# Seven block products in place of eight: gate and up projections of an MLP and an FFN on one Trainium2 core

## The chip, the core and the metric

The kernel runs on one core of a Trainium2 chip. A core has TensorE (PE in the profile; matmuls and transposes, results into PSUM), VectorE (DVE), ScalarE (ACT), GpSimd (POOL; it reads and writes SBUF only), SyncE (SP, which here issues every DMA) and 16 DMA engines between device memory and SBUF. Each engine follows its own instruction list in order and waits on semaphores. The metric is the time of one execution on the device in microseconds.

## What is computed

A block of a sequence model over x of 4 batches x 1024 tokens x 512 features, all float32:

```python
x = x + attn_block(layernorm(x))       # retention, 8 heads, chunked; then an MLP:
#   residual = x1 + o @ o_w
#   h  = rmsnorm(residual) * mlp_norm_w
#   gate, y = split(h @ gate_w)        # gate_w: 512 x 2816, so 1408 + 1408 columns
#   out = residual + (silu(gate) * y) @ down_w
x = x + ffn(layernorm(x))
#   h = silu(x @ w_gate) * (x @ w_up)  # 2048 hidden columns
#   h = in each group of 4 neighbouring columns keep the 2 of largest magnitude
#   out = h @ w_down
```

Weights and activations of every large product are split in two parts, `hi` (rounded to the matmul format) and `lo` (the rest), and each product is the sum of three matmuls, hi*hi + hi*lo + lo*hi (`mm3`, lines 345 to 347).

## The kernel before

The tokens go through three stages, one after the other.

*Attention.* 32 steps of 128 tokens (`step`, one per engine; step t is batch t % 4, chunk t // 4). A step projects Q, K, V and the gate, does one chunk of retention (`update_state` in the steps before 28), normalises, and projects out. TensorE's order in a step is written out by hand: Q and K, the transposes of the step before (`onT_turn`, L1051), V, the output projection of the step before, transposes of q and k, gate products, scores, and so on. The end of a step is a chain: ScalarE's squares, VectorE's `tensor_reduce` (L823), GpSimd's `head_scalars` (`ome`, then `ors`, L547), VectorE's multiplication by `ors` (L832), TensorE's `onT_turn`.

*MLP.* 8 tiles of 512 tokens, `tile2`. For each of 11 blocks of 128 hidden columns, `up2` makes gate and up, each 4 matmul triples of [128 weights] x [512 tokens] into one PSUM bank; ScalarE applies silu, VectorE multiplies (L901), ScalarE and VectorE split the product into hi and lo (L673, L904), and `down2_add` multiplies it back to 512 features, accumulating over the 11 blocks in 4 banks. All weights of the stage lie in SBUF, split once while the first tile runs. GpSimd adds the two residuals of a tile in one pass (`residual`, L567).

*FFN.* Two halves of 1024 hidden columns, each over the 8 tiles (`tile3`): the half's weights lie in SBUF, the partial sums of the first half go through device memory. Hidden columns come in sets of 4 x 128, so that the four members of a group lie in four tiles; `compare` (L962, with small adds at L967 to L979) counts wins between the four magnitudes, `zero_losers` (L983) clears the two smaller.

```python
def mm3(pe, dst, lh, ll, rh, rl, start, stop):
    pe.matmul(dst, lh, rh, start=start, stop=False)
    pe.matmul(dst, lh, rl, start=False, stop=False)
    return pe.matmul(dst, ll, rh, start=False, stop=stop)
```

Of the kernel before, what the change touches and what calls it, by code (L numbers as in the profile page):

```python
# [18 lines left out]
F32 = mybir.dt.float32  # L20
F32R = mybir.dt.float32r
# [13 lines left out]
FT = INTER // P  # L35
TOK = 512
SUB = TOK // P
TILES = B * L // TOK
HID = 2048
HALVES = 2  # L40
SETS = HID // HALVES // (4 * P)
# [4 lines left out]
NP2 = FT + (FT + 1) // 2  # L46
NP3 = 6 * SETS
KEPT = NP3
# [4 lines left out]
COS, SIN, DEC, GAM, MASK, IDN, NCONST = 0, 512, 1024, 1040, 1552, 1680, 1808  # L53


def build_program(nc, x, attn_norm_w, q_w, k_w, v_w, g_w, o_w, gnorm_w, mlp_norm_w, gate_w, down_w,
                  f_gate_w, f_up_w, f_down_w, consts, out):
    x_rows = x.rearrange("b (c p) d -> (b c) p d", p=P)
    x_tiles = x.rearrange("b (t s p) d -> (b t) p s d", s=SUB, p=P)
    out_tiles = out.rearrange("b (t s p) d -> (b t) p s d", s=SUB, p=P)  # L60
    x2_dram = nc.dram_tensor("x2_dram", (B * L, D), F32, kind="Internal").ap()
    y_dram = nc.dram_tensor("y_dram", (B * L, D), F32, kind="Internal").ap()
    z_dram = nc.dram_tensor("z_dram", (B * L, D), F32, kind="Internal").ap()
    xTh_dram, xTl_dram = (nc.dram_tensor(n, (TILES, P, KC * TOK), F32, kind="Internal").ap()
                          for n in ("xTh_dram", "xTl_dram"))
    x2_rows = x2_dram.rearrange("(n p) d -> n p d", p=P)
    tiles_of = lambda a: a.rearrange("(t s p) d -> t p s d", s=SUB, p=P)
    x2_tiles, y_tiles, z_tiles = tiles_of(x2_dram), tiles_of(y_dram), tiles_of(z_dram)

    with ExitStack() as ctx:  # L70
# [12 lines left out]
        ssq = sb(ctx, "ssq", [P, SUB])  # L83
        sme = sb(ctx, "sme", [P, SUB])
        srs = sb(ctx, "srs", [P, SUB])
        st3 = sb(ctx, "st3", [P, SUB, 6])
        mv3 = sb(ctx, "mv3", [P, SUB, 2])
        ve3 = sb(ctx, "ve3", [P, SUB])
        rs3 = sb(ctx, "rs3", [P, SUB])
        pool_c = sb(ctx, "pool_c", [P, 3, 8])  # L90
        warm = sb(ctx, "warm", [P, 1])
        ident = idn[:]

        Wh = sb(ctx, "Wh", [P, KEPT, PIECE], F32R)
        Wl = sb(ctx, "Wl", [P, KEPT, PIECE], F32R)

        with ExitStack() as c1:
            tab = sb(c1, "tab", [P, IDN])  # L100
            sb(c1, "hT_gap", [P, 48])
# [3 lines left out]
            qk = sb(c1, "qk", [P, 2 * H, DK])  # L105
            state = sb(c1, "state", [P, B, PAIRS * DV])
            qT = sb(c1, "qT", [P, PAIRS, P])
            v = sb(c1, "v", [P, H, DV])
            sg = sb(c1, "sg", [P, H, DV])
            sc = sb(c1, "sc", [P, H, P])  # L110
            rs = sb(c1, "rs", [P, 2 * H, DK])
            rc = sb(c1, "rc", [P, 2 * H, DK])
            x1 = sb(c1, "x1", [P, 2, D])
            onTh = sb(c1, "onTh", [P, H, P], F32R)
            onTl = sb(c1, "onTl", [P, H, P], F32R)
            W1h = sb(c1, "W1h", [P, NP1 - KEPT, PIECE], F32R)
            W1l = sb(c1, "W1l", [P, NP1 - KEPT, PIECE], F32R)
# [12 lines left out]
        x2t = sb(ctx, "x2t", [P, SUB, D])  # L130
        h2 = sb(ctx, "h2", [P, SUB, D])
        res = sb(ctx, "res", [P, SUB, D])
        h2Th = sb(ctx, "h2Th", [P, KC, TOK], F32R)
        h2Tl = sb(ctx, "h2Tl", [P, KC, TOK], F32R)
        sg2 = sb(ctx, "sg2", [P, 2, TOK])
        with ExitStack() as c2:
            W2h = sb(c2, "W2h", [P, 2 * (NP2 - KEPT) - FT % 2, PIECE // 2], F32R)
            W2l = sb(c2, "W2l", [P, 2 * (NP2 - KEPT) - FT % 2, PIECE // 2], F32R)
            u2 = sb(c2, "u2", [P, 2, TOK])
            u2h = sb(c2, "u2h", [P, 2, TOK], F32R)  # L140
            u2l = sb(c2, "u2l", [P, 2, TOK], F32R)
        with ExitStack() as c3:

            hh = sb(c3, "hh", [P, 4, TOK])
            ab = sb(c3, "ab", [P, 4, TOK])
            cmp = sb(c3, "cmp", [P, 6, TOK], BF16)
            win = sb(c3, "win", [P, 4, TOK], BF16)
            u3h = sb(c3, "u3h", [P, 4, TOK], F32R)
            u3l = sb(c3, "u3l", [P, 4, TOK], F32R)


# [49 lines left out]
        x2t_in = sem("x2t_in")  # L201
        xres_in = sem("xres_in")
        res_ok = sem("res_ok")
        ssq_ok = sem("ssq_ok")
        sme_ok = sem("sme_ok")
        srs_ok = sem("srs_ok")
        h2_ok = sem("h2_ok")
        h2T_ps = sem("h2T_ps")
        h2T_hi = sem("h2T_hi")
        h2T_lo = sem("h2T_lo")  # L210
        up2_ps = sem("up2_ps")
        sg2_ok = sem("sg2_ok")
        u2_ok = sem("u2_ok")
        u2_hi = sem("u2_hi")
        u2_lo = sem("u2_lo")
        down2 = sem("down2")
        y_ok = sem("y_ok")
        y_out = sem("y_out")

        yt_in = sem("yt_in")  # L220
        st3_ok = sem("st3_ok")
        mv3_ok = sem("mv3_ok")
        ve3_ok = sem("ve3_ok")
        rs3_ok = sem("rs3_ok")
        xn_ok = sem("xn_ok")
        up3_ps = sem("up3_ps")
        sg3_ok = sem("sg3_ok")
        hh_ok = sem("hh_ok")
# [5 lines left out]
        u3_hi = sem("u3_hi")  # L234
        u3_lo = sem("u3_lo")
        down3 = sem("down3")
        xT_out = sem("xT_out")
        xT_in = sem("xT_in")
        acc_in = sem("acc_in")
        acc_ok = sem("acc_ok")  # L240
        acc_out = sem("acc_out")


        def place(phase, at, lo, width):

            if at < KEPT:
                return Wh[:, at, lo:lo + width], Wl[:, at, lo:lo + width]
            two = (W1h, W1l) if phase == 1 else (W2h, W2l)
            if phase == 1:
                return tuple(w[:, at - KEPT, lo:lo + width] for w in two)  # L250
            half, lo = 2 * (at - KEPT) + lo // 512, lo % 512
            if width <= 512:
                return tuple(w[:, half, lo:lo + width] for w in two)
            return tuple(w[:, half:half + 2].rearrange("p a n -> p (a n)") for w in two)

        def rows2(w, j, cols=slice(None)):
            return w.rearrange("(a p) n -> p a n", p=P)[:, 2 * j:2 * j + 2, cols]

        def pieces():


            for w, first in ((q_w, Q0), (k_w, K0)):
                for j in range(2):
                    yield [(0, rows2(w, j))], [(512 * a, 512, 2 * j + a) for a in range(2)], 1, first + j
            for w, first in ((v_w, V0), (g_w, G0)):
                for kc in range(KC):
                    yield ([(0, w.rearrange("(a p) n -> p a n", p=P)[:, kc:kc + 1, :])],
                           [(0, 1024, kc)], 1, first + kc)
            for j in range(4):
                yield [(0, rows2(o_w, j))], [(0, 1024, 2 * KC)], 1, O0 + j  # L270
            gate = gate_w.rearrange("(a p) n -> p a n", p=P)
            down = down_w.rearrange("(f p) n -> p f n", p=P)
            for f in range(FT):
                yield ([(512 * g, gate[:, :, g * INTER + f * P:g * INTER + f * P + P]) for g in range(2)],
                       [(P * kc, P, KC + kc) for kc in range(KC)], 2, f)
                if f % 2 or f == FT - 1:
                    n = f % 2 + 1
                    yield [(0, down[:, f + 1 - n:f + 1, :])], [(0, 512 * n, None)], 2, FT + f // 2
            fdown = f_down_w.rearrange("(g p r) n -> g p r n", p=P, r=4)
            for half in range(HALVES):  # L280
                for s in range(SETS):
                    c0 = (half * SETS + s) * 512
                    for w, k in ((f_gate_w, 0), (f_up_w, 2)):
                        for j in range(2):
                            yield [(0, rows2(w, j, slice(c0, c0 + 512)))], "group", 3, 4 * s + k + j
                for s in range(SETS):
                    for j in range(2):
                        yield ([(0, fdown[half * SETS + s][:, 2 * j:2 * j + 2, :])],
                               [(0, 1024, None)], 3, 4 * SETS + 2 * s + j)

        PIECES = list(pieces())
        ENDS = [NP1, NP1 + NP2, NP1 + NP2 + NP3, NP1 + NP2 + 2 * NP3]
        assert len(PIECES) == ENDS[-1]
        loads_before = [sum(len(PIECES[m][0]) for m in range(n + 1) if m % SLOTS == n % SLOTS)
                        for n in range(len(PIECES))]
# [6 lines left out]
        def load_pieces(eng, first, end):  # L302
            for n in range(first, end):
                need(eng, w_lo, n - SLOTS + 1)
                for col, src in PIECES[n][0]:
                    width = src.shape[1] * src.shape[2]
                    dst = stage[:, n % SLOTS, col:col + width].rearrange("p (a n) -> p a n", a=src.shape[1])
                    eng.dma_start(dst, src).then_inc(staged[n % SLOTS], 16)

        def split_pieces(eng, first, end, hi):  # L310

            for n in range(first, end):
                loads, parts, phase, at = PIECES[n]
# [4 lines left out]
                if parts == "group":  # L318

                    for a in range(2):  # L320
                        src = raw[:, 512 * a:512 * a + 512].rearrange("p (g r) -> p r g", r=4)
                        dh, dl = (w.rearrange("p (r g) -> p r g", r=4) for w in place(phase, at, 512 * a, 512))
                        if hi:
                            ins = eng.copy(dh, src)
                        else:
                            ins = eng.tensor_tensor(dl, src, dh.bitcast(F32), ALU.subtract)
# [987 lines left out]
```

## Time and profile before

| | |
|---|---|
| median of three runs | 2765.11 us (2764.97 to 2765.68) |
| the profiled execution | 2765.84 us, span in the profile 2764.0 us |
| TensorE busy | 2737.8 us, 99% of the span, 13664 matmuls |
| VectorE / ScalarE / GpSimd busy | 1291.6 / 713.2 / 175.8 us |
| moved by DMA | 148.77 MB, mean 54 GB/s |

The span runs from the first to the last instruction that the profiler records; the execution's own time holds a little more. Matmuls are pipelined, so the recorded length of one (389 ns) overlaps its neighbours; the distance from one start to the next is what a further one costs.

### The profile page before, as it was taken

What the parts mean: (1) busy time and instruction counts of PE and PEld (TensorE: products, weight loads), DVE (VectorE), ACT (ScalarE), POOL (GpSimd) and SP (SyncE); (2) the same over time, 40 slices, a digit from 0 to 9 for tenths busy, and PEclk for the clock granted to TensorE, in tenths of its full rate; (3) what the DMA queues carried; (4) which work ended last, traced back from release to release, by engine and by line L of the source; (5) the groups of instructions that cost most, each with busy time, mean ns of one, the idle gap of its engine ahead of it and who ended that gap; (6) DMA issues with size and microseconds to landing.
All of it is one profiled execution on the core that took longest, in us unless ns stands there. A gap on an engine that the chain in (4) does not pass through costs nothing.

```text
span 2764.0 us, 33909 instructions
## 1 busy us (share of the span) xinstructions
PE 2737.8 (99%) x13664; PEld 2270.1 (82%) x13664; DVE 1291.6 (47%) x1847; ACT 713.2 (26%) x1184; POOL 175.8 (6%) x303
## 2 busy tenths in 40 slices
PE   7999999999999899999999999999999999999999
PEld 6888888888888788888888888888888888888887
DVE  6544544544544443222222145555555575554444
ACT  4222222222222342222222233222222242222221
POOL 1111111111111100000000000000000000000000
PEclk9999999999999999999999999999999999999999
DMA  4000000000001131101110133121222341121101
GB/s 154 16 22 17 15 23 15 15 23 15 15 23 46 39 115 46 46 0 46 46 46 0 46 106 107 46 76 76 80 86 77 116 141 64 61 81 70 61 31 46
DMA packets 71157, 148.77 MB, mean 54 GB/s; under 512 B 4928, under 2 KB 16320, under 8 KB 67008
## 3 DMA queue, kind: packets, MB, share of 16 engines
q1 hardware_dynamic: 71104, 148.01, 15.1%
q8 instruction: 40, 0.66, 0.1%
q14 instruction: 13, 0.11, 0.0%
HBM read 97.66 MB, written 50.33 MB: 54 GB/s over the span
## 4 chain that ended last, share of the span: by engine, by line
PE 97%; DVE 1%; ACT 1%; DMA 0%; issue 0%; POOL 0%; DVEq 0%; ACTq 0%; POOLq 0%
PE ps L345 30%; PE ps L347 29%; PE ps L346 29%; PE ps L1109 2%; PE ps L1096 1%; PE ps L1113 1%; PE ps L1051 1%; PE ps L1121 1%; PE ps L1086 1%; PE ps L1145 1%; PE ps L1036 0%; DVE Wl L339 0%; ACT Wh L337 0%; DMA stage<-L_attn_v_w 0%; DVE h2Tl L895 0%
## 5 line engine op out<-in xcount | busy, mean ns | idle before, releaser
L345 PE MATMUL ps<-h2Th,Wh 128*128 128x512 f32 x1728 | 672.6, 389 | 1.4 <-DVE h2Tl L895 1.1
L347 PE MATMUL ps<-h2Th,Wl 128*128 128x512 f32 x1728 | 672.3, 389 | 0.0
L346 PE MATMUL ps<-h2Tl,Wh 128*128 128x512 f32 x1728 | 672.2, 389 | 0.0
L345 PEld LDWEIGHTS ps<-h2Th,Wh 128*128 128x128 f32 x1728 | 324.4, 188 | 69.8 <-DVE h2Tl L895 2.0
L347 PEld LDWEIGHTS ps<-h2Th,Wl 128*128 128x128 f32 x1728 | 324.4, 188 | 67.4
L346 PEld LDWEIGHTS ps<-h2Tl,Wh 128*128 128x128 f32 x1728 | 324.4, 188 | 67.1
L345 PE MATMUL ps<-Wh,hTh 128*128 128x512 f32 x768 | 313.5, 408 | 4.4 <-DVE hTl L758 2.2
L347 PE MATMUL ps<-Wh,hTl 128*128 128x512 f32 x768 | 300.9, 392 | 0.0
L346 PE MATMUL ps<-Wl,hTh 128*128 128x512 f32 x768 | 300.6, 391 | 0.0
L901 DVE TENSOR_TENSOR u<-ps,sg 128x512 f32<-128x512 f32 x88 | 60.9, 692 | 410.6 <-ACT sg L669 410.5
L999 DVE TENSOR_TENSOR hh<-ps,sg 128x512 f32<-128x512 f32 x128 | 88.5, 691 | 308.1 <-ACT sg L719 308.0
L345 PE MATMUL ps<-Wh,u3h 128*128 128x512 f32 x496 | 194.3, 392 | 0.0
L347 PE MATMUL ps<-Wh,u3l 128*128 128x512 f32 x496 | 193.2, 389 | 0.0
L346 PE MATMUL ps<-Wl,u3h 128*128 128x512 f32 x496 | 193.0, 389 | 0.0
L719 ACT ACTIVATE sg<-ps 128x512 f32<-128x512 f32 x128 | 76.5, 598 | 411.6 <-PE ps L347 411.6
L345 PEld LDWEIGHTS ps<-Wh,hTh 128*128 128x128 f32 x768 | 144.8, 188 | 42.8 <-DVE Wl L339 5.1
L669 ACT ACTIVATE sg<-ps 128x512 f32<-128x512 f32 x88 | 52.6, 598 | 459.2 <-PE ps L347 459.2
L347 PEld LDWEIGHTS ps<-Wh,hTl 128*128 128x128 f32 x768 | 144.6, 188 | 31.5
L346 PEld LDWEIGHTS ps<-Wl,hTh 128*128 128x128 f32 x768 | 145.0, 189 | 26.2
L962 DVE TENSOR_TENSOR cmp<-ab 128x512 bf16<-128x512 f32 (+2 forms) x96 | 117.6, 1225 | 67.2 <-ACT ab L721 67.2
L733 ACT CAST u3h<-hh 128x512 fp32r<-128x512 f32 x124 | 68.2, 618 | 219.6 <-PE ps L347 202.0
L904 DVE TENSOR_TENSOR u2l<-u,u2h 128x512 fp32r<-128x512 f32 x88 | 85.4, 970 | 60.4 <-ACT u2h L673 60.4
(130 smaller groups left out, 3599.6 us busy)
## 6 DMA issues: line engine op xcount, KB each, us to landing
xt<-L_attn_hidden_states SPq DMA_DIRECT2D x32, 256.0 KB, 2.6
x_dram<-rc SPq DMA_DIRECT2D x32, 256.0 KB, 2.1
x2t<-x_dram SPq DMA_DIRECT2D x8, 1024.0 KB, 5.7
res<-L_attn_hidden_states SPq DMA_DIRECT2D x8, 1024.0 KB, 5.2
y_dram<-res SPq DMA_DIRECT2D x8, 1024.0 KB, 4.3
x2t<-y_dram SPq DMA_DIRECT2D x8, 1024.0 KB, 5.7
res<-y_dram SPq DMA_DIRECT2D x8, 1024.0 KB, 5.7
xTh_dram<-h2Th SPq DMA_DIRECT2D x8, 1024.0 KB, 4.0
```

What stands on the lines that cost most here:

```text
L345: pe.matmul(dst, lh, rh, start=start, stop=False)
L346: pe.matmul(dst, lh, rl, start=False, stop=False)
L347: return pe.matmul(dst, ll, rh, start=False, stop=stop)
L669: act.activation(sg2[:, f % 2], ps[:, 4 + 2 * (f % 2)], ACT.Silu).then_inc(sg2_ok, 1)
L719: act.activation(sg2[:, m % 2], ps[:, 4 + 2 * (m % 2)], ACT.Silu).then_inc(sg3_ok, 1)
L733: act.copy(to[:, m], hh[:, m]).then_inc(u3_hi, 1)
L901: dve.tensor_tensor(u2[:, f % 2], ps[:, 5 + 2 * (f % 2)], sg2[:, f % 2], ALU.mult)\
L904: dve.tensor_tensor(u2l[:, f % 2], u2[:, f % 2], u2h[:, f % 2].bitcast(F32), ALU.subtract)\
L962: dve.tensor_tensor(cmp[:, first:first + m], ab[:, 0:m], ab[:, m:m + 1].broadcast_to([P, m, TOK]), ALU.is_ge).then_inc(cmp_ok, 1)
L999: dve.tensor_tensor(hh[:, m], ps[:, 5 + 2 * (m % 2)], sg2[:, m % 2], ALU.mult)\
L1051: ins = pe.transpose(ps[:, 4 + j // 4, (j % 4) * P:(j % 4) * P + P], sc[:, slot(j)], ident)
L1109: ins = pe.matmul(o[j], sc[:, slot(j)], v[:, j], start=j < 2, stop=not cross, skip_group_check=True)
```

## The change

Gate and up products of both stages are made by Strassen's scheme in Winograd's form. The operand is a batch of 1024 tokens (a "macro" in the code; 4 for the MLP, then 4 for the FFN) cut into 2 x 2 blocks, token halves by feature halves (512 tokens x 256 features); the weights of one *unit* are a 2 x 2 of feature halves by {gate block, up block} of 128 columns. Eight block products become seven products P1 to P7 of combinations: the operand's (S1 to S4) are made once per batch by VectorE (`operands_rest`), the weights' once for all by *jobs*, and the results are put together by VectorE sums U2, U4, C22, C12, C21. There are 108 units, 11 in each MLP batch and 16 in each FFN batch; a unit is followed by a share of the down products of earlier sets (`downs_after`). The FFN is no longer halved, and no weights stay in SBUF: every unit's combinations (`WU`, two buffers) and every down tile (`WD`, three) are loaded from device memory (`load_up`, `load_down`).

A job makes the combinations of one MLP block, or of a quarter of an FFN set, on GpSimd (`job_combos`), splits them on ScalarE (`job_round`) and GpSimd (`job_rest`), and stores them (`store_job`); both parts pass through one buffer. The 11 MLP jobs run in attention steps 4 to 25 (two steps each), the 16 FFN jobs in units of the MLP (`JOB_UNITS`), where copies also bring neighbouring columns into member order. GpSimd also makes the lo parts for the down products (`rest`), and the hidden product of the second token half (`hidden2`); ScalarE copies P1 out of PSUM for each unit (`p1`). The loops over steps and tiles are written out on most engines. Cut to its core:

```diff
+C_P1, C_P6, C_P5, C_P7, C_P2, C_P3, C_P4 = range(7)
...
+SET_SIZES = [4, 4, 3] * 4 + [4] * 16
...
+UT_SLOTS, WD_SLOTS = 4, 3
+UA, UB, UC, UD, DOWN = 0, 1, 6, 7, 2
...
+def downs_after(n):
...
+    _, _, s, u = unit(n)
+    if u < 2:
+        return downs(s - 2, 1, 2 * u, 2 * u + 2) if s >= 2 and place_in_macro(s) else []
+    if s == 0:
+        return []
+    return downs(s - 1, 0) if SET_SIZES[s] == 3 else downs(s - 1, 0, 2 * u - 4, 2 * u - 2)
...
+JOB_UNITS = {0: (0, 0), 1: (0, 1), 2: (1, 0), 3: (1, 1), 4: (2, 0), 5: (2, 1), 7: (3, 0), 8: (3, 1)}
...
         @block.sync
...
+            def store_job(job, piece):
+                sp.wait_ge(job_lo, 5 * job + (5 if piece else 2))
+                first, end = (4, 7) if piece else (0, 4)
+                s, r = divmod(job - JOBS2, 4)
+                for part in range(2):
+                    made = job_buffers(job)[1 + part].bitcast(F32)
+                    up = made[:, 0:(end - first) * COMBO]
+                    if job < JOBS2:
+                        sp.dma_start(wu_dram[job][:, part, first:end].rearrange("p c j n -> p (c j n)"), up)\
+                            .then_inc(job_out, 16)
+                    else:
+                        for m in range(4):
+                            sp.dma_start(wu_dram[JOBS2 + 4 * s + m][:, part, first:end, r // 2, 64 * (r % 2):64 * (r % 2) + 64],
+                                         up.rearrange("p (c m g) -> p c m g", m=4, g=64)[:, :, m]).then_inc(job_out, 16)
...
         @block.gpsimd
...
+            def job_combos(job):
+                raw = job_buffers(job)[0]
+                pool.wait_ge(scaled if job < JOBS2 else raw_in, (4 if job < JOBS2 else 64) * (job + 1))
+                pool.tensor_tensor(raw[:, C_P5], raw[:, RAW_U1], raw[:, C_P1], ALU.subtract).then_inc(combo_ok, 1)
+                pool.tensor_tensor(raw[:, C_P7], raw[:, C_P3], raw[:, RAW_U1], ALU.subtract).then_inc(combo_ok, 1)
...
+            for t in range(1, STEPS):
+                job, piece = step_job(t)
+                if piece == 1:
+                    job_rest(job, 0)
+                if t + 1 < STEPS:
+                    norm_scalars(t + 1)
+                if piece == 0:
+                    job_combos(job)
+                if piece == 1:
+                    job_rest(job, 1)
+                if t == STEPS - 2:
+                    xn_scalars(0)
                 head_scalars(t)
...
+            for n in range(UNITS):
...
+                for k in downs_after(n):
+                    rest(k)
+                if piece == 0:
+                    job_combos(job)
+                if piece is not None:
+                    job_rest(job, piece)
...
+                hidden2(n)
...
         @block.scalar
...
+            def job_round(job, piece):
...
+                act.wait_ge(combo_ok, 4 * job + 4)
+                need(act, job_out, job_stored(job, piece - 1))
+                act.copy(dst, src).then_inc(job_hi, 1)
...
+            for n in range(UNITS):
...
+                act.wait_ge(prod_ps, 7 * n + 1)
...
+                act.copy(p1[:], ps[:, UA]).then_inc(p1_ok, 1)
+                for k in downs_after(n):
+                    hidden_round(k)
+                if u % 2 == 0:
+                    magnitudes(s - 1, u // 2)
...
+                act.activation(sg1[:], ps[:, UA], ACT.Silu).then_inc(sg1_ok, 1)
+                if piece is not None:
+                    job_round(job, piece)
...
+                act.activation(C21[:], C21[:], ACT.Silu).then_inc(sg2_ok, 1)
...
         @block.vector
...
+                dve.tensor_tensor(U2[:], ps[:, UB], p1[:], ALU.add).then_inc(sum_ok, 1)
...
+                dve.tensor_tensor(U4[:], ps[:, UC], U2[:], ALU.add).then_inc(sum_ok, 1)
...
+                need(dve, hh2_ok, n)
+                dve.tensor_tensor(C22[:], ps[:, UD], U4[:], ALU.add).then_inc(sum_ok, 1)
+                select_early(s, u)
...
+                dve.tensor_tensor(C12[:], ps[:, UB], U4[:], ALU.add).then_inc(sum_ok, 1)
+                hidden1(n)
...
+                dve.tensor_tensor(C21[:], ps[:, UD], U2[:], ALU.add).then_inc(sum_ok, 1)
+                select_late(s, u)
...
         @block.tensor
...
+            def product(n, c, bank, start, stop):
+                for j in range(2):
+                    ins = mm3(pe, ps[:, bank], WU[:, n % 2, 0, c, j], WU[:, n % 2, 1, c, j], XCh[:, c, j], XCl[:, c, j],
+                              start and j == 0, stop and j == 1)
+                ins.then_inc(prod_ps, 1)
...
+                product(n, C_P1, UA, True, True)
...
+                product(n, C_P6, UB, True, True)
...
+                product(n, C_P5, UC, True, True)
...
+                product(n, C_P7, UD, True, True)
+                pe.wait_ge(p1_ok, n + 1)
+                product(n, C_P2, UA, False, True)
+                pe.wait_ge(sum_ok, 5 * n + 1)
...
+                product(n, C_P3, UB, True, True)
+                pe.wait_ge(sum_ok, 5 * n + 3)
+                product(n, C_P4, UD, False, True)
```

## Rows read from the trace of the kernel before

**Rows 1.** The page: part 1 (busy us, share, count), part 4 (chain).

```profile
PE 2737.8 (99%) x13664; PEld 2270.1 (82%) x13664; DVE 1291.6 (47%) x1847; ACT 713.2 (26%) x1184; POOL 175.8 (6%) x303
...
PE 97%; DVE 1%; ACT 1%; DMA 0%; issue 0%; POOL 0%; DVEq 0%; ACTq 0%; POOLq 0%
```

**Rows 2.** Stretches: length, busy us by engine, PE clock, DMA share, GB/s.

```profile
0.00:100.00 100.00, 85.56 (x470) 68.34 (x471) 62.00 (x73) 39.02 (x52) 11.73 (x35) 1.00 0.33 112
935.00:1000.00 65.00, 58.01 (x286) 47.59 (x285) 30.60 (x51) 30.36 (x62) 7.64 (x5) 0.92 0.42 130
948.00:954.00 6.00, 0.39 (x8) 0.20 (x4) 3.60 (x4) 2.61 (x5) 1.84 (x2) 0.71 0.67 245
954.00:960.00 6.00, 5.42 (x16) 4.37 (x17) 2.94 (x6) 4.55 (x13) 0.76 (x2) 0.50 0.27 105
2700.00:2764.00 64.00, 60.39 (x267) 49.69 (x265) 31.25 (x49) 12.00 (x20) 0.00 (x0) 0.99 0.14 50
```

**Rows 3.** The page's costliest groups: busy us, mean ns, idle before.

```profile
L345 PE MATMUL ps<-h2Th,Wh 128*128 128x512 f32 x1728 | 672.6, 389 | 1.4 <-DVE h2Tl L895 1.1
```

**Rows 4.** Timeline of TensorE in the MLP: start us, length, engine, line, operation.

```profile
1204.72 0.39 PE L345 MATMUL ps<-h2Th,Wh 128*128 128x512 f32 x1
...
1210.16 0.39 PE L345 MATMUL ps<-W2h,u2h 128*128 128x512 f32 x1
```

**Rows 5.** VectorE's groups by shape.

```profile
L999 DVE TENSOR_TENSOR hh<-ps,sg 128x512 f32<-128x512 f32 x128 | 88.5, 691 | 308.1 <-ACT sg L719 308.0
...
L962 DVE TENSOR_TENSOR cmp<-ab 128x512 bf16<-128x512 f32 (+2 forms) x96 | 117.6, 1225 | 67.2 <-ACT ab L721 67.2
...
L967 DVE TENSOR_TENSOR win<-cmp 128x512 bf16<-128x512 bf16 x32 | 13.6, 425 | 1.1
```

**Rows 6.** DMA: two stretches, an issue (us to landing), SP's timeline.

```profile
971.00:976.00 5.00, 5.00 (x23) 4.13 (x22) 1.39 (x2) 2.36 (x6) 0.00 (x0) 1.00 1.03 286
1748.00:1760.00 12.00, 12.00 (x58) 10.02 (x57) 8.74 (x16) 3.15 (x7) 0.00 (x0) 1.00 0.56 225
...
y_dram<-res SPq DMA_DIRECT2D x8, 1024.0 KB, 4.3
...
1009.26 0.92 SPq L308 DMA_DIRECT2D stage<-L_attn_gate_w  x2
```

**Rows 7.** GpSimd's groups by shape.

```profile
L567 POOL TENSOR_TENSOR res<-res,x2t 128x2048 f32<-128x2048 f32 x8 | 37.3, 4666 | 385.0 <-DMA res<-L_attn_hidden_states 382.1 <-ACT h L659 2.9
...
L537 POOL TENSOR_TENSOR nrm<-nrm 128x1 f32<-128x1 f32 x32 | 6.4, 199 | 2.5
```

**Rows 8.** ScalarE's groups: a copy to straight, one from strided columns.

```profile
L673 ACT CAST u2h<-u 128x512 fp32r<-128x512 f32 x88 | 54.6, 620 | 67.2 <-DVE u L901 67.2
...
L324 ACT CAST Wh<-stage 128x512 fp32r<-128x512 f32 x32 | 33.8, 1105 | 1.5 <-DMA stage<-L_ffn_w_gate 1.5
```

**Rows 9.** Timelines of GpSimd and VectorE in the MLP's second tile.

```profile
1071.63 4.61 POOL L567 TENSOR_TENSOR res<-res,x2t 128x2048 f32<-128x2048 f32 x1 [53.33 <-DMA res<-L_attn_hidden_states]
...
1071.85 4.94 DVE L904 TENSOR_TENSOR u2l<-u,u2h 128x512 fp32r<-128x512 f32 x1 [0.69 <-ACT u2h L673]
```

**Rows 10.** Timelines: a step with state update, step 30, the first MLP product.

```profile
511.91 1.65 POOL L547 TENSOR_TENSOR ors<-ome,pool_c 128x8 f32<-128x8 f32 x1
...
513.92 1.22 DVE L832 TENSOR_TENSOR sc<-sc,ors 128x1024 f32<-128x1024 f32 x1
...
515.75 1.04 PE L1051 MATMUL ps<-idn,sc 128*128 128x128 f32 x8
...
918.02 0.69 DVE L758 TENSOR_TENSOR hTl<-ps,hTh 128x512 fp32r<-128x512 f32 x1 [2.82 <-ACT hTh L592]
...
921.29 1.22 DVE L823 TENSOR_REDUCE oss<-rs 128x8 f32<-128x1024 f32 x1 [2.58 <-ACT rs L632]
...
925.83 1.09 PE L1051 MATMUL ps<-idn,sc 128*128 128x128 f32 x8
...
967.04 0.50 PE L345 MATMUL ps<-h2Th,Wh 128*128 128x512 f32 x1 [0.49 <-DVE h2Tl L895]
```

More of the change, by code:

```diff
@@ new lines, with step_job, unit_job, job_stored @@
+JOB_STEP = 4
+XN_UNITS = (5, 6, 8, 9)
+GAP = 16
+def step_job(t):
+    at = t - JOB_STEP
+    return divmod(at, 2) if 0 <= at < 2 * JOBS2 else (None, None)
+def unit_job(n):
+    macro, f, _, _ = unit(n)
+    if macro < 4 and f in JOB_UNITS:
+        q, piece = JOB_UNITS[f]
+        return JOBS2 + 4 * macro + q, piece
+    return None, None
+def job_stored(job, piece):
+    if piece < 0:
+        job, piece = job - 1, 1
+    if job < JOBS2:
+        return 96 * job + (96 if piece else 32)
+    return 96 * JOBS2 + 288 * (job - JOBS2) + (288 if piece else 128)
@@ L233, in build_program, with place @@
         kept = sem("kept")
[L234 to L244, printed above, removed]
+        def place(at, lo, width):
             if at < KEPT:
                 return Wh[:, at, lo:lo + width], Wl[:, at, lo:lo + width]
[L248 to L254, printed above, removed]
@@ L273, in pieces @@
[L273 to L289, printed above, removed]
+                yield rows2(o_w, j), [(0, 1024, 2 * KC)]
@@ new lines, in split_pieces @@
+                for col, width, norm in PIECES[n][1]:
+                    scale = norms[:, norm:norm + 1]
+                    src = raw[:, col:col + width]
+                    dh, dl = place(n, col, width)
+                    if hi:
+                        ins = eng.activation(dh, src, ACT.Copy, scale=scale)
+                    else:
+                        ins = eng.scalar_tensor_tensor(out=dl, in0=src, scalar=scale, in1=dh.bitcast(F32),
+                                                       op0=ALU.mult, op1=ALU.subtract)
@@ new lines, in add_input @@
+            def add_input(macro, half):
+                pool.wait_ge(res_in[half], 16 * (macro + 1))
+                pool.wait_ge(xr_in, 16 * (2 * macro + half + 1))
+                for s in range(SUB):
+                    pool.tensor_tensor(res[:, half, s], res[:, half, s],
+                                       raw2[:, 2 * s:2 * s + 2].rearrange("p a n -> p (a n)"), ALU.add)\
+                        .then_inc(res_sum, 1)
+            for n in range(UNITS):
+                macro, f, _, _ = unit(n)
+                job, piece = unit_job(n)
+                for k in downs_after(n):
+                    rest(k)
+                if piece == 0:
+                    job_combos(job)
+                if piece is not None:
+                    job_rest(job, piece)
+                if macro < 4 and f in SUM_UNITS:
+                    add_input(macro, SUM_UNITS[f])
+                hidden2(n)
+                if f == XN_UNITS[1] and macro < MACROS - 1:
+                    xn_scalars(macro + 1)
+                if n + 1 in MACRO_FIRST and n + 1 < UNITS:
+                    for k in sum(downs_between(macro), []):
+                        rest(k)
@@ L582, in _ @@
+            for k in downs(SETS - 2, 1) + downs(SETS - 1, 0) + downs(SETS - 1, 1):
+                rest(k)
         @block.scalar
@@ L811, in step @@
                     make_x1(t + 1)
+                if last:
+                    xn_scale(0, 0, BSUB)
                 dve.wait_ge(s_ps, t + 1)
```

1214 lines of the change are left out of this document (621 added, 593 removed).

## The prediction

> **What bounds the kernel now.** I read the page's parts 1 and 4 first: TensorE is busy for 2737.8 of 2764.0 us, so only 26.2 us of the span are anything else, and 97% of the chain that ended last is TensorE's own work [rows 1]. The stretches show where the 26.2 us lie: 14.4 us in the first 100 us, 3.6 us in the last 64, and nearly all of the rest where the attention gives way to the MLP [rows 2]. So the time falls only when TensorE gets less to do, and it rises wherever another engine stops hiding behind it. The groups give the amount: gate and up products of both halves are 3 x 1728 matmuls of 128x512 [rows 3]. Their 389 ns overlap; the price of one is the pitch. In the timeline, 24 matmuls lie between 1204.72 and 1210.16 us, so one costs 5.44 / 24 = 0.2267 us [rows 4].
>
> **What is removed.** A unit (one gate block and one up block over 1024 tokens) took 2 x 4 x 2 x 3 = 48 matmuls and takes 7 x 2 x 3 = 42. There are 44 units in the MLP and 64 in the FFN: 108 x 6 = 648 matmuls fewer, 648 x 0.2267 = 146.9 us. The pitch doesn't change: still 128 weights by 512 moving columns. Transposes (256 of the normalised rows) and down products keep their number. TensorE's waits that are already satisfied cost nothing: none shows between the up and down products above. Base: 2764.0 - 146.9 = 2617.1 us. The rest is what no longer hides.
>
> **A unit with its two down products** is 42 + 24 matmuls, 15.0 us; one without, 9.5 us. VectorE now does five sums and one product of 128x512 at 0.69 us. In the FFN it also selects, per 512 tokens: compares 117.6 / 32 = 3.7 us, six passes at 0.42 and one of twice their width at no more than the 0.69 of a full pass, four products at 0.69, together 9.7 us, twice in four units [rows 5]. Adding up down sums (8 x 0.69 in four units), 22 operand passes and at most 24 norm passes in sixteen units, that is 4.1 + 4.8 + 1.4 + 1.0 + 1.0 = 12.3 us at most, of 15.0. The tightest link is C22: the sum of P7 is ready at about 6.5 us into the unit, and P4, which accumulates on P7's bank, starts at 8.2. So VectorE fits, with 1.7 us to spare there. In the first unit of an FFN batch there are no down products, and selection of the last set of the batch before holds C12 until 11.7 us where P6 of the next unit would start at 10.9: about 1 us in each of three batches, 3 us.
>
> **Between batches** 32 transposes, 16 ScalarE copies and 22 VectorE passes make the next operands. From the first transposes, VectorE's eighteenth pass (S3 of the second half, which gates P1) comes 14.2 us later; six down products and transposes cover 15 us. I cost it at nothing; without that cover it would be 7 times some 14 us.
>
> **Loads.** Per unit 1.8 MB of combinations and two down tiles of 0.5 MB are streamed. Large rows moved 225 GB/s at 0.56 of the engines, 402 GB/s at full [rows 6]: 7.2 us of 15. Two buffers leave each some 14 us to be late. Hidden.
>
> **The jobs** are the new work that I don't expect to hide. Each makes seven combinations of 256 columns and their high and low parts. Eleven run in attention steps 4 to 25; sixteen run inside MLP units, four per batch, in unit pairs (0,1), (2,3), (4,5), (7,8), and each is a serial chain over four engines, whose next raw load waits for it:
> - GpSimd's four combinations. A 2048-element pass takes 4.67 us and a 1-element pass 0.20, so 2.2 ns an element: 256 in 0.75 us, 512 in 1.3 [rows 7]. 3.2 us.
> - ScalarE's reordering copy of 1024: the strided 512 costs 1.1 us against 0.62 straight [rows 8], so 2.0 us.
> - Two GpSimd passes of 512, strided: between 1.3 (straight) and 2.0 (the same surcharge as ScalarE's); I take 1.45, nearer the row of its own engine: 2.9 us.
> - The first store: 256-byte pieces, 256 for each DMA engine. No row shows such a store. 512-byte pieces moved 286 GB/s with the engines full, 29 ns a piece; at the large rows' rate 256 bytes would take 10 ns (lower bound); at half the 512-byte pieces' rate, 59 ns (upper). A line through 512 bytes in 29 and 2048 in 82 gives 20, a piece as dear as a 512-byte one 29; I take 24: 6.1 us, and 1.7 to land (1 MB: 4.3 us less 2.6 of moving) [rows 6]. 7.8 us.
> - ScalarE must wait for that store, then its copies of 768 and 512 and GpSimd's last pass: 5.1 us.
> - SP issues ten stores at 0.46 to 0.5 us [rows 6], 5 us, then the next raw load, 4 us.
>
> Sum 30.0 us per job. While a job is late, ScalarE stands in front of the p1 copy of the next unit (P2 waits for it), and GpSimd's product of the second token half stands behind the job's passes (C22 and so P4 wait). In the first batch, units 0 to 5 have no down products at all, since no earlier set exists: 6 x 9.5 = 57 us for three jobs. The first raw load is issued only after the last x2 row is stored, 10 us late: 10 + 30 + 30 + 21 + 3.4 = 94.4 us against 66.6 until the seventh unit's P4 ends, a loss of 28 us, in stalls of 6 us and more. TensorE did next to nothing from 948 to 954 us, and the clock granted to it from 954 to 960 was 0.50, 1.2 of its 2.4 GHz [rows 2]; for stalls as long as that I add 2 us. In the other three MLP batches the pairs last 19, 27.2, 27.2 and 30 us; the second and third job lose 2.8 us each: 17 us in all.
>
> **In the attention** a job's first low parts are placed right behind GpSimd's `ors`. GpSimd and VectorE can shut each other out: a VectorE pass with both inputs in SBUF, 0.69 us alone, started 0.22 us after a GpSimd pass and took 4.94, until that one ended [rows 9]. In a step with state update `ors` ends at 513.56, VectorE multiplies it in at 513.92 to 515.14, and TensorE needs the result at 515.75: 0.6 us to spare [rows 10]. One GpSimd pass of 1.3 us in between costs 0.7, two cost 2.0, none 0: eleven steps, 0 to 22 us; I take 8. In step 30 the statistics of the first MLP batch (16 short VectorE passes, 6.2 us) stand between 918.7 and the reduction of 921.29, and GpSimd's scalars behind them: TensorE's transposes, at 925.83, come 5 us later [rows 10]. The transition itself: before, the first MLP product starts at 967.04 [rows 10]; after, I count 18 operand passes from 951.9 us on, and P1 at 966 to 968. 1 us. The tail has one more selection than down products cover: 2 us.
>
> **Sum:** 2617.1 + 28 + 2 + 17 + 3 + 8 + 5 + 1 + 2 = 2683 us of span. The profiled execution took 2765.84 us for its span of 2764.0; the median of three, 2765.11, is 1.1 over the span, so 2684 us.
>
> **Rivals.**
> - *The jobs hide.* If pieces cost 10 to 15 ns and the raw loads come early, the chain is under the 27 us of a pair and only the first batch loses some us: 2617 + 19 (the other terms) + 1 = 2637 us. For it: large rows run at 402 GB/s. Against: the pairs of 19 us are short even then. 0.15.
> - *The small stores are dear, and the kernel is slower than before.* Each job stores 448 small pieces per engine; some 13 jobs lie where every microsecond counts (3 in the first batch, 3.3 in each other). At 59 ns, 35 more than I take, a job is 15.7 us longer: 13 x 15.7 = 204 us, 2888 us. It decides from 81 us on, that is 6.2 us a job or 14 ns a piece: at 38 ns and more the change loses. Against: 512-byte loads took 29 ns. For: nothing before stores so little at a time. 0.14. The Trainium skill, page "DMA: Bandwidth & Descriptors", section Specifications, speaks for it: below 512 bytes per transfer it says an engine reads, modifies and writes, short of line rate. No row here shows a store under that size; the norm loads under it are too short to tell.
> - *The lock binds the FFN.* If GpSimd's three passes of a unit (3.9 us) are added to VectorE's 12.3 us in full, a unit needs 16.2 us and not 15.2 with its share of transposes: 1 us x 64, 2684 + 64 = 2748 us. For it: [rows 9]. Against: sums read PSUM, and two thirds of a unit's GpSimd passes fall ahead of the selection. 0.10. The Trainium skill, "SBUF — State Buffer", section Who interferes with whom, limits the exclusion to VectorE passes with two SBUF inputs or in a two-port mode, which the five sums are not; [rows 9] is such a two-input pass.
>
> **Numbers.** My forecast has 0.61, with 2650 to 2725 as its own range. 0.2% is 5.5 us, about what a measurement here can tell from no change. Faster: 0.61 + 0.15 + 0.08 of the lock's; the same 0.02; slower 0.14. The range reaches down to the first rival and up to the lock: 2637 to 2760 us; below it lies some 0.05, above it the dear stores, 0.15.
>
> **What the profile after would show.** 4536 up matmuls at 0.227 us; no TensorE wait inside FFN units but some 1 us at batch starts; waits of P2 on ScalarE's p1 copy and of P4 on VectorE's C22 in the first MLP batch's units 3 and 5, 6 us each, with ScalarE idle on the job's stores or GpSimd's combinations; DMA near 0.9 busy in the MLP and 0.5 in the FFN; `sc` of L832's successor stretched by up to 1.3 us in every other attention step. The prediction is wrong if a 256-byte piece is far from 24 ns, if GpSimd's strided passes are far from 1.45 us, or if TensorE waits in most FFN units.

## The result and the profile after

The changed kernel takes 2722.24 us (2719.78 to 2724.37, four runs) beside 2765.22 us before: a ratio of 0.9844, interval 0.9827 to 0.9861. That is 43 us less, where 81 were forecast. The profiled execution took 2724.37 us for a span of 2722.5.

Part 1 of its page, which answers to [rows 1]:

```profile
PE 2620.6 (96%) x13016; PEld 2157.4 (79%) x13016; DVE 1544.1 (57%) x2277; ACT 768.6 (28%) x1167; POOL 862.9 (32%) x886
```

Two of its groups of instructions (count | busy, mean ns | idle time just before, and what ended it), the first to be set beside [rows 3]:

```profile
L409 PE MATMUL ps<-XCh,WU 128*128 128x512 f32 x1512 | 598.2, 396 | 64.4 <-DVE C L1197 31.2 <-ACT p L868 26.3 <-DMA WU<-wu_dram 4.4
...
L707 POOL TENSOR_TENSOR res<-res,raw 128x512 f32<-128x512 f32 x32 | 40.0, 1284 | 80.8 <-DMA raw<-L_attn_hidden_states 80.8
```

TensorE does 648 matmuls less, as worked out (3 x 1512 = 4536 up products). But 102 us of the span are no TensorE work, where 26 were [rows 1], and 64.4 of them lie ahead of the up products: 31.2 in waits for VectorE's C22, 26.3 for ScalarE's p1 copy. The stretches (length, PE busy, granted clock, DMA share, GB/s) are start, attention, transition, the four MLP batches and the FFN, and they say where:

```profile
0.00:100.00 100.00, 86.67 (x473) 1.00 0.32 110
100.00:900.00 800.00, 795.90 (x4819) 1.00 0.19 64
900.00:977.00 77.00, 67.39 (x375) 0.93 0.19 76
977.00:1165.00 188.00, 160.40 (x687) 0.95 0.76 250
1165.00:1352.00 187.00, 175.03 (x761) 0.97 0.85 283
1352.00:1538.00 186.00, 174.08 (x760) 0.97 0.86 284
1538.00:1725.00 187.00, 172.79 (x757) 0.98 0.85 282
1725.00:2460.00 735.00, 734.04 (x3286) 1.00 0.58 214
```

The FFN loses 1 us in 735. The MLP loses 28, 12, 12 and 14 us of TensorE time, and more by the clock, since busy time at half the clock counts as busy.

A finer measure is the distance from one unit's p1 copy on ScalarE to the next one's, less the unit's matmuls (42, 54 or 66 at 0.2267 us: 9.52, 12.24 or 14.96 us). By it the first MLP batch loses 34.5 us and the other three 52.6: 26.0 in their units 0 to 2, 6.2 in units 3 to 5, 20.5 in units 6 to 9. In the FFN, units inside a batch come every 14.96 us, with nothing lost but 0.8 us at each batch's start. A loss below zero, as in some rows of the table further down, means that the copy before had come late without TensorE standing for it as long. The experiments are read by these sums.

### The profile page after: what moved, and what is told of

Same layout as the page of the kernel before. It is cut to its first block and busy times, and to the rows that moved or that the text cites. A ratio compares the mean times of both kernels' runs of the same rounds, so it can differ in the third digit from the quotient of the medians.

```text
span 2722.5 us, 33700 instructions
## 1 busy us (share of the span) xinstructions
PE 2620.6 (96%) x13016; PEld 2157.4 (79%) x13016; DVE 1544.1 (57%) x2277; ACT 768.6 (28%) x1167; POOL 862.9 (32%) x886
## 5 line engine op out<-in xcount | busy, mean ns | idle before, releaser
L409 PE MATMUL ps<-XCh,WU 128*128 128x512 f32 x1512 | 598.2, 396 | 64.4 <-DVE C L1197 31.2
L410 PE MATMUL ps<-XCl,WU 128*128 128x512 f32 x1512 | 592.7, 392 | 0.0
L411 PE MATMUL ps<-XCh,WU 128*128 128x512 f32 x1512 | 592.7, 392 | 0.0
L409 PEld LDWEIGHTS ps<-XCh,WU 128*128 128x128 f32 x1512 | 286.3, 189 | 139.9 <-DVE C L1197 39.5
L692 POOL TENSOR_TENSOR UTl<-hh,UTh 128x512 fp32r<-128x512 f32 x216 | 279.2, 1315 | 229.4 <-ACT UTh L848 229.4
L409 PE MATMUL ps<-WD,UTh 128*128 128x512 f32 x864 | 340.2, 394 | 7.0 <-POOL UTl L692 3.4
L410 PE MATMUL ps<-WD,UTh 128*128 128x512 f32 x864 | 337.6, 391 | 0.0
L411 PE MATMUL ps<-WD,UTl 128*128 128x512 f32 x864 | 337.5, 391 | 0.0
L411 PEld LDWEIGHTS ps<-XCh,WU 128*128 128x128 f32 x1512 | 286.4, 189 | 60.5
L410 PEld LDWEIGHTS ps<-XCl,WU 128*128 128x128 f32 x1512 | 286.9, 190 | 58.5
L701 POOL TENSOR_TENSOR hh<-C 128x512 f32<-128x512 f32 x108 | 149.1, 1381 | 535.9 <-ACT C L880 535.9
L409 PEld LDWEIGHTS ps<-WD,UTh 128*128 128x128 f32 x864 | 163.3, 189 | 44.8 <-POOL UTl L692 9.4
L411 PEld LDWEIGHTS ps<-WD,UTl 128*128 128x128 f32 x864 | 163.1, 189 | 34.3
L410 PEld LDWEIGHTS ps<-WD,UTh 128*128 128x128 f32 x864 | 163.3, 189 | 33.2
```

Of the source, the lines that this page charges most:

```text
L409: pe.matmul(dst, lh, rh, start=start, stop=False, skip_group_check=True)
L410: pe.matmul(dst, lh, rl, start=False, stop=False, skip_group_check=True)
L411: return pe.matmul(dst, ll, rh, start=False, stop=stop, skip_group_check=True)
L692: pool.tensor_tensor(UTl[:, k % UT_SLOTS], hh[:, s % 2, m, half], UTh[:, k % UT_SLOTS].bitcast(F32), ALU.subtract).then_inc(ut_lo, 1)
L701: pool.tensor_tensor(hh[:, s % 2, u, 1], C21[:], C22[:], ALU.mult).then_inc(hh2_ok, 1)
```

## The experiments

Theory J is the one on record: the jobs' chain over four engines, to which TensorE's order is tied through the p1 copy and C22. All times below are medians, in three rounds against the kernel before; losses are those of the profiled execution.

| kernel | us | ratio to before | first batch loses | batches 2 to 4: units 0-2, 3-5, 6-9 |
|---|---|---|---|---|
| the change | 2722.24 | 0.9844 (0.9827-0.9861) | 34.5 | 26.0, 6.2, 20.5 |
| no jobs in the MLP | 2640.56 | 0.9550 (0.9534-0.9566) | 6.8 | 0.0, 0.0, 0.0 |
| raw load first | 2705.00 | 0.9780 (0.9764-0.9797) | 26.9 | 14.6, 8.3, 18.0 |
| one store for four | 2698.96 | 0.9764 (0.9748-0.9780) | 28.9 | 18.0, -1.6, 10.2 |
| GpSimd after sc | 2717.12 | 0.9827 (0.9811-0.9844) | 36.2 | 24.3, 6.7, 18.9 |
| product first | 2723.71 | 0.9856 (0.9840-0.9873) | 35.0 | 24.1, 8.2, 17.4 |
| long rows | 2671.71 | 0.9661 (0.9645-0.9677) | 23.8 | 15.1, -4.8, 3.0 |
| all orders | 2667.41 | 0.9649 (0.9633-0.9665) | 20.1 | 9.6, 0.2, 5.3 |
| residual load first | 2706.43 | 0.9788 (0.9771-0.9804) | 33.0 | 21.4, 8.1, 7.7 |
| first raw load early | 2725.53 | 0.9856 (0.9839-0.9872) | 36.8 | 22.5, 6.8, 18.0 |
| two jobs in the attention | 2654.00 | 0.9604 (0.9588-0.9620) | 8.3 | 8.2, 2.7, 4.8 |

**No jobs in the MLP.** The edit:

```
-JOB_UNITS = {0: (0, 0), 1: (0, 1), 2: (1, 0), ... 8: (3, 1)}
+JOB_UNITS = {}
-    return n % FT if n < UNITS2 else FT + (n - UNITS2) % 16
+    return n % FT
```

> The sixteen jobs inside the MLP units are left out (their raw loads, combinations, copies, passes and stores), and the FFN's up products read the MLP's combinations and down tiles instead, so the result of the FFN is not the reference's; the number and size of all matmuls and of all streamed loads stay. Theory J: what the MLP batches lose against their matmuls, some 87 us, is the jobs' serial chain. Then the time falls from 2722 to 2628-2645 us, the MLP shows no TensorE wait over 1.5 us inside units, and PE's granted clock in 1000-1700 us is 0.99 or more. Rival W: the loss is the streaming of weights itself (1.8 MB a unit and two down tiles): then at least half of it stays, 2680 us or more, with waits for WU or WD. Rival L: GpSimd and VectorE shut each other out in ordinary unit work: then most of it stays too, with waits for C, and units without a job longer than 15.0 us.

Stretches of this run, as above:

```profile
977.00:1165.00 188.00, 184.06 (x815) 0.98 0.60 218
1165.00:1352.00 187.00, 186.67 (x841) 1.00 0.66 234
```

From its second batch on no unit loses anything, though the streamed weights alone keep the DMA engines 0.66 busy. So the jobs cost 2722.24 - 2640.56 = 81.7 us, and rivals W and L are out. The 6.8 us that stay in the first batch are one wait of TensorE, for the third unit's weights (3.7 us here, 4.4 after the change), and what follows it. That load took 13.1 us to land here and 15.1 after the change, where 7.4 is the median after the change: SP had just issued four loads of 1 MB (the residual and the rows of the next batch), and the DMA engines were full, share 1.00 from 985 to 1000 us. SP's timeline after the change:

```profile
982.96 0.98 SPq L515 DMA_DIRECT2D res<-x_dram  x2
983.99 1.83 SPq L500 DMA_DIRECT2D stage<-x_dram  x2
987.10 2.22 SPq L503 DMA_DIRECT2D WU<-wu_dram  x1
```

That those four loads make it late is read from the trace; no run issues them later.

**Raw load first.** In SP's loop:

```
+                if piece == 1 and n + 1 < UNITS2 and unit_job(n + 1)[1] == 0:
+                    load_raw(job + 1)
                 if piece == 1:
                     store_job(job, 1)
```

> Only SP's order changes: the raw load of the second and third job of an MLP batch is issued ahead of the ten stores that end the job before it, not behind them. Theory J, with the raw load as a link of the chain: it lands some 5.8 us earlier, eight jobs, 3 to 4 us each come back: 2690-2700 us. Rival S: the link that counts is the wait of ScalarE for the first store or GpSimd's passes, and the raw load waits on nothing that matters: 2717-2722 us. If the delayed stores hold up the next round in their place, the gain is 5 to 12 us.

17 us come back, between the full gain and the damped one that was named last. Units 0 to 2 halve their loss; units 3 to 5 lose 2 us more. The raw load is a link of the chain, but not worth all of its 5.8 us.

**One store for four.** wu3_dram holds set, partition, part, combination and member, columns:

```
-for m in range(4):
-    sp.dma_start(wu_dram[JOBS2 + 4 * s + m][:, part, first:end, r // 2, 64 * (r % 2):64 * (r % 2) + 64],
-                 up.rearrange("p (c m g) -> p c m g", m=4, g=64)[:, :, m]).then_inc(job_out, 16)
+sp.dma_start(wu3_dram[s][:, part, 4 * first:4 * end, r // 2, 64 * (r % 2):64 * (r % 2) + 64],
+             up.rearrange("p (c g) -> p c g", g=64)).then_inc(job_out, 16)
```

> The combinations of the FFN lie in DRAM by sets of four units, so that the four stores of 64-column pieces of one half become one: 2 stores instead of 8 and 4 instead of 10, with the same 256-byte pieces; the FFN's weight loads then move pieces of 1 KB. Theory J, with SP's issues (0.54 us each) as the price of the stores: 12 issues fewer a job, 3.2 us off the first store and 3.2 off the next raw load: 2680-2697 us. Rival P: the 256-byte pieces set the price (24 ns each, 6.1 us for the first store, as forecast): 2710-2722 us. Rival F: the 1 KB loads slow the FFN: units longer than 14.96 us there.

23 us come back in the medians (the runs spread from 2690.39 to 2702.50, and the profiled one is the lowest): 2 us above theory J's range, 11 below rival P's. Rival F is out: the FFN's units stay at 14.96 us. From the timelines of SP and ScalarE, the median over the sixteen jobs: the time from the first store's issue to ScalarE's second copy falls only from 6.35 to 5.55 us, and the issues that end a job (ten, now four) from 6.1 to 4.15. The first store's issues themselves take 1.5 us instead of 4.3, so they ran beside the moving: by the trace's DMA packets a 256-byte piece took 18 ns, and 256 of them on each DMA engine take 4.6 us.

**GpSimd after sc.** In GpSimd's attention loop:

```
                 if piece == 1:
+                    pool.wait_ge(on_ok, t)
                     job_rest(job, 0)
```

> In the attention, GpSimd waits ahead of a job's first low parts until VectorE has multiplied the scalars of the step before into sc, so the two passes no longer lie beside each other. Theory: the 0.57 us by which every second step from 5 to 25 is late is that pass, stretched from 1.2 to 2.3 us: 6 us come back, 2716 us, and the MLP's first product starts at 971 instead of 977 us. Rival: the step is late for another reason of the jobs (ScalarE's copies of 1024 and 768 ahead of qT, or the loads and stores), and nothing changes, 2722 us; or the low parts, now 1.5 us later, hold up ScalarE's second round, and the steps get longer.

Timeline of GpSimd and VectorE in a step after the change, to be set beside [rows 10], and below it the same step of this run:

```profile
514.49 1.65 POOL L626 TENSOR_TENSOR ors<-ome,pool_c 128x8 f32<-128x8 f32 x1
516.10 3.84 POOL L665 TENSOR_TENSOR bl<-stage 128x512 fp32r<-128x512 f32 x2
516.50 2.31 DVE L1067 TENSOR_TENSOR sc<-sc,ors 128x1024 f32<-128x1024 f32 x1
```

```profile
511.51 1.65 POOL L626 TENSOR_TENSOR ors<-ome,pool_c 128x8 f32<-128x8 f32 x1
513.52 1.22 DVE L1068 TENSOR_TENSOR sc<-sc,ors 128x1024 f32<-128x1024 f32 x1
514.81 2.53 POOL L665 TENSOR_TENSOR bl<-stage 128x512 fp32r<-128x512 f32 x2 [1.66 <-DVE sc L1068]
```

Side by side the VectorE pass takes 2.31 us and GpSimd's two take 3.84; one after the other 1.22 and 2.53. The 0.57 us in each of eleven steps are gone (against the kernel before, GpSimd's `ors` moves by +6.2 us from step 4 to step 25 after the change and by -0.6 here), the MLP's first product starts at 971.84 instead of 977.38 us, and the time falls by 5.1 us. The theory holds.

**Product first.** In GpSimd's unit 6, `hidden2(n)` goes ahead of `add_input(macro, 0)`. The reading behind it, after the change: SP's issues, GpSimd, VectorE and TensorE in units 5 to 7 of the second batch.

```profile
1254.14 2.02 SPq L492 DMA_DIRECT2D wu_dram<-bh  x4
1256.20 0.78 SPq L495 DMA_DIRECT2D wd_dram<-bh  x1
1257.02 5.54 SPq L492 DMA_DIRECT2D wu_dram<-bl  x4
1262.60 0.49 SPq L495 DMA_DIRECT2D wd_dram<-bl  x1
1263.13 0.43 SPq L580 DMA_DIRECT2D raw<-L_attn_hidden_states  x1
```

```profile
1270.26 4.97 POOL L707 TENSOR_TENSOR res<-res,raw 128x512 f32<-128x512 f32 x4 [12.41 <-DMA raw<-L_attn_hidden_states]
1275.18 1.27 POOL L701 TENSOR_TENSOR hh<-C 128x512 f32<-128x512 f32 x1
...
1276.58 0.69 DVE L1197 TENSOR_TENSOR C<-ps,U 128x512 f32<-128x512 f32 x1 [7.43 <-POOL hh L701]
...
1277.33 0.79 PE L409 MATMUL ps<-XCh,WU 128*128 128x512 f32 x1 [4.83 <-DVE C L1197]
...
1282.86 0.39 PE L409 MATMUL ps<-WD,UTh 128*128 128x512 f32 x1
```

Read it upwards: TensorE's P4 waits for C22, VectorE for GpSimd's product, GpSimd stood 12.4 us for the residual's rows, and SP issued that load behind ten stores.

> Only GpSimd's order in unit 6 of each MLP batch changes: the product of the second token half goes ahead of the four residual sums, which wait for a load of 1 MB that SP issues behind the ten stores of the third job. Theory: the 7.3 to 8.1 us that unit 7 loses in batches 2 to 4 (3.4 in the first) are TensorE waiting for C22, which waits for that product: some 26 us come back, 2693-2700 us, and unit 7 loses under 1 us. Rival: unit 7 loses them to the fourth job itself, whose raw load is as late as before: nothing or little changes, 2715-2722 us, or the loss moves to unit 8.

The theory fell: 2723.71 us, no gain. Unit 7 lost 7 us as before. GpSimd still stands for the load (8.5 us idle, then 5.45 us of sums), and now the next down product is what comes late:

```profile
1272.53 5.45 POOL L707 TENSOR_TENSOR res<-res,raw 128x512 f32<-128x512 f32 x4 [8.53 <-DMA raw<-L_attn_hidden_states]
...
1281.70 0.80 PE L409 MATMUL ps<-WD,UTh 128*128 128x512 f32 x1 [5.53 <-POOL UTl L692]
```

So it doesn't help to move one of GpSimd's passes while its whole queue stands; the load has to come earlier, which the run "residual load first" tries.

**Long rows.** As one store for four, with

```
+at = UPW * r + COMBO * first
+sp.dma_start(wu3_dram[s][:, part].rearrange("p c j n -> p (c j n)")[:, at:at + COMBO * (end - first)], up)
```

> As in the run with one store for four, but the columns of a job aren't sorted into the four units: each partition's 3 or 4 KB go to DRAM as one row, so the same bytes leave in rows sixteen times and more as long and no piece is under 512 bytes (the FFN's weights then lie in the wrong places, and its result isn't the reference's). Theory J: the number of issues, not the size of the pieces, made the stores long: within 6 us of the run with one store, 2690-2702 us. Rival P: 256-byte pieces cost 24 ns each as forecast, twelve times what their bytes need: 4 to 5 us less for each job's first store, half of the jobs feel it: 2660-2680 us.

27 us less than with the same number of stores in 256-byte pieces, as rival P had it in size; but not by its price. ScalarE's wait behind the first store falls by 1.2 us only, from 5.55 to 4.35, and 1.2 / 256 = 5 ns is what the small size added to a piece there. The 24 costed held 14 for it, since the forecast gave the bytes alone 10; the expectation's "twelve times what their bytes need" is too much by far. The DMA packets in the traces are of the same order, in the median 18 ns for 256 bytes and 159 for 4096, which is 9.9 for each 256. The issuing gets shorter too. The longest case is this store, `bl` of the first job, on SP's timeline with pieces and with long rows:

```profile
995.17 0.36 SPq L492 DMA_DIRECT2D wu_dram<-bh  x1
995.57 8.09 SPq L492 DMA_DIRECT2D wu_dram<-bl  x1
```

```profile
994.86 0.33 SPq L493 DMA_DIRECT2D wu_dram<-bh  x1
995.23 0.45 SPq L493 DMA_DIRECT2D wu_dram<-bl  x1
```

The issues that end a job fall from 4.15 to 2.45 us in the median. How the 27 us divide between moving and issuing no run shows; by the two medians a job's chain is 1.2 and 1.7 us shorter. The price of a piece, 18 ns, was far under the 38 at which the change would have lost. The Trainium skill, page "DMA: Bandwidth & Descriptors", section Specifications, puts full rate at transfers of 512 bytes and more; the packets agree in direction, with 18 ns against 9.9 for 256 bytes.

**Residual load first.** SP's block with the load of `x_batches` into `raw` goes ahead of `store_job(job, 1)`.

> Only SP's order changes: the load of the residual's 1 MB is issued ahead of the ten stores that end the third (and the fourth) job of an MLP batch, not behind them. With the product put first, unit 7 lost the same 7 us: GpSimd stood 12 us for that load whichever of its own passes came behind. Theory G: GpSimd standing for the late load is unit 7's loss; issued some 9 us earlier it lets GpSimd go on in time, units 6 to 8 lose under 2 us together instead of 6.9: 2700-2708 us. Rival T: the load is as late as its traffic makes it (7 us to land beside the stores), half of the loss stays: 2710-2716 us. Rival R: the fourth job's own raw load sets it: 2718 us or more.

2706.43 us, 15.8 less, as theory G said. Units 6 to 9 of batches 2 to 4 lose 7.7 us in all, where they lost 20.5; that is 2.6 a batch, a little over the 2 that the theory named. GpSimd's wait for that load, by this run's waits (total, times, longest), beside 80.8 us after the change:

```profile
POOL res L707 <- DMA raw<-L_attn_hidden_states: 37.1, 8, 6.3
```

**First raw load early.** At the top of SP's unit 10: `need(sp, res_sum, 2 * SUB * (macro + 1))`, then the load.

> Only SP's order changes: the raw load of the first job of MLP batches 2 to 4 is issued at the top of the unit before the batch, ahead of the wait for that unit's last product, not behind it. Theory: units 0 to 2 of these batches lose 8.7, 6.7 and 10.5 us because the first job begins some 5 us late, and its pair is the 19 us one; 3 to 4 us a batch come back: 2709-2714 us. Rival: that job has 5 us to spare, since ScalarE takes it up only behind sg1 of the unit, and the first store (7.5 to 9 us there) sets the loss: 2717 us or more.

2725.53 us: nothing gained, the rival holds. The first job's combinations now begin 16.9 us before ScalarE's copy, so they wait, and the copy comes 5.9 to 6.0 us behind the batch's first p1 copy in all three batches, where it came 7.3, 6.7 and 11.2 us behind it. Only the fourth batch gains by that, and units 0 to 2 lose 22.5 us instead of 26.0. What is long there is the first store: 8.7 to 10.1 us from issue to ScalarE's second copy, in a pair of two 9.5 us units. That it sets the loss is the rival's reading; no run changes that store alone.

**All orders** joins the edits "raw load first", "one store for four", "GpSimd after sc", "product first", "residual load first" and "first raw load early".

> All four edits together (raw load ahead of the stores, one store for four, GpSimd's wait for sc in the attention, product ahead of the residual sums), and two more of the kind: the residual's load ahead of the stores, and the raw load of a batch's first job at the top of the unit before. The result is the reference's. Theory J: the chain is then some 20 us a job, and only the pairs without down products in the first batch and the two passes of the second unit are late: of the 80 us that the jobs lose 25 to 40 stay, 2660-2680 us. Rival: the chain has a floor in GpSimd's and ScalarE's own passes (some 14 us a job) that the pairs feel whatever the order: 2685 us or more.

2667.41 us, inside theory J's range, and its rival is out. The chain isn't some 20 us, though: the first three jobs of a batch follow each other in 25 to 31 us, and 35 us of loss stay, 20 in the first batch.

**Two jobs in the attention**, on top of it: `step_job` runs to step 29, and in the first batch `{1: (0, 0), 3: (0, 1), 7: (1, 0), 8: (1, 1)}`.

> All orders as in the run before with that name, and two of the FFN's jobs move from the first MLP batch into attention steps 26 to 29, so that the first batch keeps two: one with a unit free between its halves (units 1 and 3), one in units 7 and 8. The result is the reference's. Theory J: the first batch loses 20 us because three jobs of some 26 us lie in six units of 9.5 us; now it loses 5 to 9 (5 of it the first weight load), and the attention hides its two: 2651-2658 us. Rival: what the first batch loses is the start itself (cold loads, weights and rows together), not the number of its jobs: 2663 us or more. Rival: ScalarE's copies, twice as long with the columns sorted, hold up attention steps 26 to 29 by 1 us each: 3 to 4 us of the gain go.

2654.00 us, the fastest: 0.9604 of before. The first batch loses 8.3 us, nearly all of it at the third unit's weights (one wait of 6.4 us for WU, 3.7 without jobs); no attention step grew. The theory's range held; both rivals are out.

## Why the prediction was right in direction and 38 us short

2722 us lies inside the stated range, 2637 to 2760, and just inside the forecast's own, 2650 to 2725. What was removed and the chain of a job came out as worked out; what went wrong is where that chain was said to cost something.

- **Base.** 648 matmuls fewer, and an FFN of 14.96 us a unit with 1.0 us of waits in 735: as worked out. The lock doesn't bind the FFN. Beside GpSimd, the pass with two SBUF inputs (`sc`) went from 1.22 to 2.31 us in eleven attention steps, while none of the 540 sums that read PSUM took over 0.70. The Trainium skill, page "SBUF — State Buffer", section Who interferes with whom, draws the line there: a VectorE pass with one SBUF input, outside the two-port modes, keeps clear of GpSimd; the trace agrees.
- **Between batches:** nothing, as costed. **FFN batch starts:** 0.8 us each, 1 was said.
- **Attention:** 0.57 us in each of eleven steps, 6.2 us; 8 was said. **Step 30:** `ors` comes 4.1 us later; 5 was said. The first MLP product starts at 977.38 instead of 967.04 us [rows 10], 10.3 us; 14 was the sum with the transition.
- **The chain of a job:** 30.0 us was said. The median links after the change are raw load 4.9, combinations 3.0, copy and low parts 5.2, first store to second copy 6.35, second copies and last pass 5.3, ten issues 6.1: 31 us. That the sums agree is in part luck: the first store was taken 1.4 us too long (24 ns a piece, where the packets show 18), the raw load and the ten issues 2 us too short. The upper bound of 59 ns a piece was too high in itself: half the bytes per second of the 512-byte pieces makes 29 ns for 256 bytes, and 59 is half as many pieces.
- **First batch:** 28 us was said, with 2 for the clock. It lost 34.5, 6.8 of which also show without jobs: 27.7 for the jobs. Units 3 and 5 waited for the p1 copy 6.9 us each, as described. The 27.7 so near the 28 is in part luck too: the first raw load is issued 3.8 us after the batch's first product, and the second job follows the first by 35 us, not 30. The 6.8 us were costed at nothing ("Two buffers leave each some 14 us"): that asked how long a weight load may take, not which loads SP had issued ahead of it.
- **The step that failed:** "the pairs last 19, 27.2, 27.2 and 30 us; the second and third job lose 2.8 us each: 17 us in all". Batches 2 to 4 lost 52.6 us. Units 3 to 5 lost 6.2 (one job a batch, 2 us each). But the first pair, 19 us for a chain of 30, was taken as free, and the prediction gives no reason for it: units 0 to 2 lost 26.0 us. An earlier raw load alone doesn't help there, since ScalarE takes the job up behind sg1 anyway ("first raw load early", 22.5); a shorter chain does (14.6 to 18.0 in three runs, 9.6 with all orders). And the fourth pair, 30 us long, was taken as free too: units 6 to 9 lost 20.5 us, of which the residual's load behind the third job's ten stores makes 12.8 (the run that moves it). The prediction asked of each job's steps what waits for them; it didn't ask what else stood in SP's queue behind the stores, and GpSimd's behind that load.
- **The signs and rivals.** The prediction named three signs of being wrong: a 256-byte piece far from 24 ns (18), a strided GpSimd pass far from 1.45 us (1.57), TensorE waiting in most FFN units (it doesn't). None of them tells of the 38 us. Its rivals are out: the jobs don't hide, a piece is far from 59 ns, and the lock doesn't bind.
- **The clock.** Behind the 4.8 us stall at 1277.33 the granted clock was 0.50, 1.2 of 2.4 GHz, and twelve matmuls took 5.53 us instead of 2.72:

```profile
1277.40:1282.00 4.60, 4.60 (x10) 0.50 1.05 396
```

Over the four batches 51 matmuls started 0.42 to 0.43 us after the one before: some 10 us, an estimate from those starts, where 2 were said.

In sum: the MLP's jobs cost 84 us of the profiled span (2722.5 - 2638.1; 81.7 by the medians) and not 47, the first weight loads 6.8 and not 0, the rest some 5 us less than said.

## What to carry to other kernels

Work that is spread over several in-order queues is priced by the shortest slot that its whole chain has to fit into, not by the sum of its passes, and every slot has to be checked, the first and the last too. For each issue that is added to a DMA queue, ask which load stands behind it and which engine stands for that load: two changes in the order of SP's issues alone, with no work taken away, gave 17 and 16 us back, and a third gave nothing, since ScalarE took up that job hardly sooner. When moving the waiting pass inside its queue gains nothing, it is the queue that stands, and the awaited thing must come earlier.

## What the runs showed of the hardware that was not expected

Issuing a store can itself take long. In the run with one store for four, with 512 KB in 256-byte pieces just issued, the next such issue held SP for 8.09 us; with long rows it took 0.45 us, though the DMA engines were as full (share 1.01 and 1.00 from 985 to 1003 us). That is the longest case: there, the same issue took 2.2 to 4.0 us in the first jobs of the other batches and 0.9 to 1.7 in the rest. In the changed kernel the same pair of halves, four issues each, took 5.36 and 4.27 us in the first job and about 2.1 us each in most others. While SP is held, every load behind the store is late. Why an issue is held isn't shown. A quick issue doesn't make the data land early either: with long rows ScalarE's second copy still came 11.1 us behind the first job's store, where it was 12.3 with pieces.
